# When VectorE takes the max units of a fused attention block, and how they are dealt to its stages

**Profiler page.** How to read it: one execution, slowest core, us unless ns; L and a number is a source line. 1 busy time by engine, 2 the same in 40 slices (tenths; PEclk the granted TensorE clock), 3 DMA queues, 4 the chain that set the end, 5 groups by cost and what they waited for, 6 DMA issues and landing times.

```text
span 162.2 us, 3550 instructions; the slowest of 8 cores (161.0 to 162.2 us)
## 1 busy us (share of the span) xinstructions
PE 142.6 (88%) x1328; PEld 95.5 (59%) x1328; DVE 110.1 (68%) x295; ACT 79.3 (49%) x152; POOL 45.9 (28%) x110
## 2 busy tenths in 40 slices
PE   0459999999999999995999999999998899999833
PEld 0348777887566765673556554656565676675521
DVE  4779776663996769937999999799972231325452
ACT  3127887843114334123475656584858656673210
POOL 4475936820003200200033222323232630231100
PEclk9999999999999999999999999999999999999985
DMA  7699786548994344436454894000000000000003
GB/s 146 168 324 372 126 245 181 149 132 178 240 232 109 83 124 71 62 46 194 106 161 76 172 236 185 6 2 4 0 4 2 6 0 4 0 4 0 0 7 123
DMA packets 15928, 17.35 MB, mean 107 GB/s; under 512 B 2656, under 2 KB 12384, under 8 KB 15656
## 3 DMA queue, kind: packets, MB, share of 16 engines
q1 hardware_dynamic: 15912, 17.14, 43.0%
HBM read 7.93 MB, written 0.52 MB: 52 GB/s over the span
## 4 chain that ended last, share of the span: by engine, by line
PE 64%; DVE 16%; ACT 9%; DMA 4%; issue 2%; POOL 2%; SPq 1%; DVEq 0%; ACTq 0%
PE banks L960 11%; PE banks L1062 11%; PE banks L1015 9%; PE banks L1047 8%; PE banks L1019 8%; DVE junk L754 6%; PE banks L1070 5%; DMA ks<-in_x 4%; PE banks L1022 4%; DVE mx L757 2%; ACT pt L648 2%; DVE rest L800 2%; PE banks L1108 2%; ACT split L564 2%; PE banks L971 2%
## 5 line engine op out<-in xcount | busy, mean ns | idle before, releaser
L648 ACT ACTIVATE pt<-banks 128x512 f32<-128x512 f32 (+3 forms) x72 | 40.8, 599 | 21.5 <-PE banks L1047 20.7
L754 DVE CUSTOM_DVE_ANT_0 junk<-banks,strip 128x512 bf16<-128x512 f32 x64 | 42.6, 686 | 4.8 <-PE banks L960 4.7
L960 PE MATMUL banks<-ks,qs 96*128 96x512 bf16 x96 | 35.6, 387 | 2.6 <-DVE mx L754 2.4
L523 POOL TENSOR_SCALAR_AFFINE_SELECT pt<-pt 32x128 f32<-32x128 f32 x64 | 19.6, 309 | 58.4 <-ACT pt L648 57.6
L1047 PE MATMUL banks<-qs,ks 106*128 106x128 bf16 (+7 forms) x288 | 27.3, 219 | 1.3 <-ACT pt L648 1.1
L1047 PEld LDWEIGHTS banks<-qs,ks 106*128 106x128 bf16 x288 | 20.5, 98 | 10.6 <-ACT pt L648 2.7
L1062 PE MATMUL banks<-pt,vg 128*32 128x128 f32 (+7 forms) x576 | 23.4, 279 | 0.6 <-POOL pt L523 0.6
L757 DVE TENSOR_REDUCE mx<-banks 128x1 f32<-128x512 f32 x32 | 22.0, 687 | 0.5 <-PE banks L960 0.5
L960 PEld LDWEIGHTS banks<-ks,qs 96*128 96x128 bf16 x96 | 9.1, 97 | 18.5 <-DVE mx L754 10.3
L494 POOL TENSOR_TENSOR w_lo<-ks,w_hi 128x512 fp32r<-128x512 f32 x8 | 10.3, 1283 | 30.0 <-ACT w_hi L548 30.0
L1062 PEld LDWEIGHTS banks<-pt,vg 128*32 128x32 f32 x576 | 12.9, 109 | 6.8 <-issue 2.2
(11 more groups left out here) (95 smaller groups left out, 187.0 us busy)
## 6 DMA issues: line engine op xcount, KB each, us to landing
ks<-split SPq DMA_DIRECT2D x48, 128.0 KB, 3.0
ks<-in_x SPq DMA_DIRECT2D x8, 256.0 KB, 7.3
qs<-split SPq DMA_DIRECT2D x24, 64.0 KB, 2.0
ks<-in_wk SPq DMA_DIRECT2D x4, 256.0 KB, 7.2
ks<-in_wq SPq DMA_DIRECT2D x4, 256.0 KB, 6.3
ks<-in_wv SPq DMA_DIRECT2D x1, 1024.0 KB, 9.5
wo_sb<-in_wo SPq DMA_DIRECT2D x1, 1024.0 KB, 10.6
ks<-k_rows SPq DMA_DIRECT2D x4, 160.0 KB
```

Source lines behind the costliest of these rows:

```text
L523: pool.affine_select(out=blk, in_=blk, compare_op=ALU.is_ge, fill=0.0, base=0, pattern=[[0, HG], [1, OWN]], channel_multiplier=-1).then_in ...
L648: act.activation(dst, src, ACT.Exp, scale=Q_SCALE).then_inc(s_exp, 1)
L754: dve.tensor_tensor_reduce(junk[:, AT[x] % RING, :], ring_bank(x), strip[:, :], 1.0, LOW, ALU.add, ALU.max, dst).then_inc(s_emptied, 1)
L960: pe.matmul(bank, qs[0:TERMS, t, j, i * P:(i + 1) * P], ks(t)[0:TERMS, j, c * CH:(c + 1) * CH], start=True, stop=True).then_inc(s_filled, 1)
```

**Timings so far.**

| | us |
|---|---|
| time, median of 3 runs | 165.35 (165.13 to 165.47) |
| time of the profiled execution | 164.24 |
| its span on the profiled core, the slowest | 162.2 |
| TensorE (PE) busy | 142.6 (88%) |
| VectorE (DVE) busy | 110.1 (68%) |
| ScalarE (ACT) busy | 79.3 (49%) |
| max units, reduce with mask (L754), 64 | 42.6 |
| max units, plain reduce (L757), 32 | 22.0 |
| matmuls of the max units (L960), 96 | 35.6 |

**Computes.**

```python
q, k, v = (x @ W.T + b).reshape(b, l, h, hd).transpose(0, 2, 1, 3)   # one each
scores = jnp.einsum('bhqd,bhkd->bhqk', q, k) / math.sqrt(hd)
scores = jnp.where(causal, scores, -jnp.inf)
att = jax.nn.softmax(scores, axis=-1)
out = jnp.einsum('bhqk,bhkd->bhqd', att, v).transpose(0, 2, 1, 3).reshape(b, l, d)
return out @ Wo.T + bo
```

**Change tried.** VectorE's order in a projection: before, the rest, the first half of the projection's ring items, part 3, the other half; after, all items but the last, the rest, the last item, part 3. The deal of the 96 max units over the stages:

| | projections | round 0 | round 1 | round 2 |
|---|---|---|---|---|
| before | 40 | 24 | 24 | 8 |
| after | 44 | 18 | 18 | 16 |

The units of round 2 are spread over its first 10 steps instead of its first 7, and the max rows of round 3 come behind the scores of step 44 instead of 41.

```diff
-LAST_UNITS = TT - 1
-EARLY = 16
+LAST_UNITS = TT + 2
+
+BY_PROJ = (NU, 20, 0, 0)
+BY_ROUND = ((NU, NU, 14, 0), (NU, NU, NU, 8), (NU, NU, NU, NU))
...
-ROOMS = {9: 6, 10: 6, 11: 2, 12: 5, 13: 3, 14: 2, 15: 3, 16: 5, 17: 1, 18: 3, 19: 5}
+ROOMS = {9: 6, 10: 6, 11: 2, 12: 6, 13: 2, 14: 3, 15: 5, 16: 5, 17: 2, 18: 3, 19: 5}
...
-    items += [("max rows", 0)] + [("max unit", 1, v) for v in range(4, EARLY)]
+    items += [("max rows", 0)] + [("max unit", 1, v) for v in range(4, BY_PROJ[1])]
...
-        items = [("max unit", t + 1, v) for v in range(EARLY, NU)]
+        before = BY_ROUND[t - 1] if t else BY_PROJ
+        items = [("max unit", t + 1, v) for v in range(before[t + 1], NU)]
...
-            items += [("max rows", t + 1)] + [("max unit", t + 2, v) for v in range(2, EARLY)]
+            items += [("max rows", t + 1)] + [("max unit", t + 2, v) for v in range(2, BY_ROUND[t][t + 2])]
         else:
             steps = steps[:LAST_UNITS]
             after_step[steps[-1] + 3].append(("max rows", t + 1))
...
                 items = AFTER_PROJ[u]
-                half = len(items) // 2
+
+                for x in items[:-1]:
+                    empty(x)
                 if PROJ[u][0] != "v":
                     rest_1(u)
-                for x in items[:half]:
+                for x in items[-1:]:
                     empty(x)
                 if u == 6:
                     causal_masks()
                 if PROJ[u][0] != "v":
                     part_3(u)
-                for x in items[half:]:
-                    empty(x)
```

**Estimate beforehand.** TensorE was taken to set the end: projections -1.05, rounds 0 and 1 -2.15 and -0.5, round 2 +1.45, late max rows +0.9, in sum -1.35 us. So 164.0 us, between 162.6 and 165.5; faster 0.76.

**Effect.** The edit saved 2.8% of the run time.

The kernel after takes 160.68 us (160.31 to 160.94, 4 runs) where the one before took 165.38 us beside it: a ratio of 0.972, with a 95% interval of 0.969 to 0.974. The change makes it 4.7 us faster.

A forecast was written before the change was run, and what follows sets the result against it.

The forecast's parts named there:

- waits of 1.23 and 0.54 us for ring banks: End of the projections: TensorE's waits behind a projection's rest should go with the units ahead of it, 1.77 us less.
- four more units: Projections: four units moved in cost TensorE 0.18 us each, taken as 0.7 us, leaving the projections 1.05 us shorter.
- 12 units less at 0.18 us: Rounds 0 and 1: 18 units each, 12 fewer together, were to save 2.15 us.
- plus 0.5 us: Rounds 0 and 1: an estimated further saving of 0.5 us, for a slope steeper at 24 units than the mean.
- The 0.18 us: Price of a max unit: rounds 0 and 1 at 16.98 us each against round 2 at 14.11, over 16 units.
- 1.45 us for eight more units: Round 2: going from 8 to 16 units at 0.18 us each was to add 1.45 us.
- 0.9 us for the max rows: Before round 3: rows three steps later need 3.5 us where 2.64 us is there, so TensorE waits 0.9 us more.
- The strongest counter-case of the forecast: Round 2 as tight for VectorE as round 1, late max rows stalling TensorE 2 us: 165.9 us; slower given 0.15.

The follow-up runs named there:

- that execution: The new deal with the old order, but the third max unit of projection 14 moved to projection 13: 165.63 us, ratio to before 1.001.

**Why the prediction was wrong: the direction held, the size was under a third of what came.**

The forecast was 164.0 us, 1.35 us less than before; the kernel took 160.68 us, 4.7 us less. The main cause of the outcome is that the change takes away TensorE's waits for VectorE, at two places, and with the first of them the falls of TensorE's clock that followed it (a fall: the granted clock goes to half for some us). The places are the end of the projections, where VectorE's new order ends the waits, and rounds 0 and 1, where the new deal leaves VectorE fewer units. By stages, on a core whose clock stays up, from the first max unit to the scores of round 3 the kernel went from 86.77 to 83.22 us: 1.23 us less in the projections, 3.80 us less in rounds 0 and 1, 1.48 us more in round 2. The other 1.15 us goes with the clock, as told below. A max unit is one matmul of TensorE into one of three ring banks and one reduce of VectorE, which frees the bank; the change moves 12 of the 48 units of rounds 0 and 1, 4 into the projections and 8 into round 2.

**Projections: near in sum, by luck.** The forecast said 1.05 us less: waits of 1.23 and 0.54 us for ring banks go, four more units cost 0.7 us. The mechanism is the one that the trace after shows (0.28 us of that wait is left), and the sum was 1.23 us. Both terms were too small, and the errors nearly cancel. With the new order alone the projections took 36.37 instead of 39.01 us, 2.64 us less where 1.77 us was read off the idle columns. Part of a wait doesn't show as idle time, probably since the ends of matmuls are modelled: in rounds 0 and 1, too, TensorE shows 0.8 us of idle time before and lost 2.15 us to VectorE. The four units then cost 1.41 us, 0.35 each.

**Rounds 0 and 1: with the clock the step that failed most.** The forecast gave 12 units less at 0.18 us, plus 0.5 us: 2.65 us. It was 3.80 us. The 0.18 us was the mean slope between rounds of 24 units and one of 8, as if one engine set the time over that whole range. It doesn't. (The core that it was read from also stood 0.3 us longer in round 1 than the other seven.) With 24 units VectorE was busy for 97% of round 0, and the 12 units taken out of the two rounds gave 0.32 us each; with 8 units it was busy for 65%, and there a unit more cost 0.11 us. With VectorE's reduces of these rounds cut to half their columns, and every matmul kept, the two rounds fell from 33.65 to 31.50 us: 2.15 of the 3.80 us was VectorE's pace. The 12 matmuls less were worth the other 1.65 us, but only as VectorE's work went with them: six more reduces a round in the kernel after, with no matmul more, took the rounds back from 29.85 to 33.14 us, so that the 12 matmuls alone gave 0.5 us. The two parts don't add up like terms; the slower engine sets the round.

**Round 2: the same error with the other sign.** The forecast added 1.45 us for eight more units and 0.9 us for the max rows (the maxima that the scores of round 3 need), which come three steps later, 2.35 us. It was 1.48 us. The late rows cost 0.59 us: from the scores of step 44 to those of round 3 it took 3.23 instead of 2.64 us, with 0.39 us of visible wait for the transfer. The eight units cost the remaining 0.9 us, 0.11 us each instead of 0.18; VectorE had 35% of that round free before, and TensorE stood idle for 1.05 of its 14.1 us. No run changed one of the two alone, so the split is read off the timelines.

**The clock: not in the forecast at all.** The profiled execution of before shows a granted clock of 1.00 wherever the change acts, on all 8 cores, and took 164.24 us, while the median is 165.4 us. In 31 other executions of before, 64 of 248 cores ran at a mean clock under 0.982, none to five in an execution; in four of after, none of 32. These counts are floors, since a core that fell can still have a mean of 0.982 to 0.985. A fall at the end of the projections costs its core 1.5 us (39.01 against 40.57 us, in the kernel with the halved reduces, which keeps the old order), and the time is that of the slowest core. On average the slowest core of before had a span of 163.1 us and the median core 161.6; of after, 158.6 and 157.9. That gap of before, 1.5 us, shrank to 0.7. The remaining 0.4 us lies behind the scores of round 3, where the profiled cores took 34.2 us in the mean instead of 34.6; all of them end at half clock there, on some from later on than on others, and whether the change has a part in that is open.

The stop brings the falls: in the kernel with the old deal and the new order, where none of the 8 profiled cores has one, a stop of 2.68 us put at the end of the projections brought them back on at least 35 of 80 cores, with a granted clock of 0.50 in the 4 us behind it on one of them, and the time rose from 161.69 to 165.05 us, 2.2 us of that by the stop itself. The Trainium skill, in "TensorE: Matmul & The Clock Gate", section "HAM oscillation — how this bites in real kernels", describes waits for DMAs between groups of matmuls, after which the gate is back at half its pulses and the next group runs cold. The traces agree on what follows a wait, but the waits here were for VectorE and shorter than the waits that the Trainium skill tells of there, and not every core fell: of two cores with the same waits, 1.23 us and 0.54 or 0.55 us, one had a granted clock of 0.60 in the stretch behind them and the other stayed at 1.00. The Trainium skill, in the same page under "What's actually happening", has the gate's watch run freely, not tied to the kernel's start. That would fit, but no run here shows it.

**What each half of the change is worth.** The forecast took them as terms that add up: by its terms the order gives 1.77 us and the deal loses 0.4 us (0.7 + 1.45 + 0.9 against 2.65). VectorE's new order alone (all of a projection's ring items but the last ahead of its own part of the projection) gives 161.69 us, 3.45 us of the 4.7. The new deal of the units over the stages alone, with the old order, gives 167.86 us, 2.7 us slower than before: its gain in the rounds is the same to 0.01 us, but three units within projection 14 make a second stop of TensorE there, and both stops have falls of the clock behind them. With the new order the deal gains 1.0 us more.

The strongest counter-case of the forecast, 165.9 us by a round 2 bound by VectorE and a stall of 2 us at the late rows, didn't come: round 2 took 15.6 us and that stall cost 0.59 us.

**What to carry to other kernels.**

Don't read the price of a unit of work as a mean slope between a full stage and an idle one: look at how busy each engine is in the stage that loses the work and in the one that gets it, as here a unit taken out where VectorE was 97% busy gave 0.32 us, and one put in where it was 65% busy cost 0.11 us. When an engine must empty a few shared banks, give it the banks that are full before the item that another engine has yet to release; else every item waits behind that one, and once all the banks are full, the producer stops too. And when the median of a kernel on 8 cores lies above its profiled execution, look at the clocks of all cores in all runs before summing up one trace.

**What the runs showed of the hardware.**

A stop of TensorE in two pieces, 1.23 and 0.54 us with 0.9 us of matmuls between them, was followed by the lower clock level on some cores and not on others with the same waits. In the kernel with the new deal and the old order, at least 16 of 32 cores had such a fall (mean clock under 0.982). A pair of 0.53 and 0.76 us, at projection 15, left the clock at 1.00 on all 8 cores of that execution. In the projections a core with one fall took 1.5 us more, with two 2.8 us, which is nearly as much as the stop itself: the matmul of a max unit took 0.61 us there instead of 0.39. Where the fall reached into round 0, behind a single stop of 2.68 us, it cost 0.6 to 0.8 us, and 1.9 to 2.3 us on the two cores on which it lasted twice as long. A single wait of 0.98 us, in the kernel with six more reduces a round, was followed by a fall on one of 8 cores.
